# A graph layer on one core: 64-byte rows for the position table, biases folded into weights, the gate's skip half as a column

**Profile.** How to read it: one execution, slowest core, us unless ns; L and a number is a source line. 1 busy time by engine, 2 the same in 40 slices (tenths; PEclk the granted TensorE clock), 3 DMA queues, 4 the chain that set the end, 5 groups by cost and what they waited for, 6 DMA issues and landing times. The chain is left out here.

```text
span 4010.4 us, 82597 instructions
## 1 busy us (share of the span) xinstructions
PE 3191.2 (80%) x20349; PEld 2865.3 (71%) x20349; DVE 2954.1 (74%) x8073; ACT 1923.6 (48%) x4227; POOL 2377.7 (59%) x2687
## 2 busy tenths in 40 slices
PE   3777887576767777776776166599999999999999
PEld 2555665566756676765665144499999999999999
DVE  4656777455555565555556767699999999999998
ACT  2545665122212222221211155587777777777776
POOL 4656776555545555554551033477777777777775
PEclk9989999788888988888888598899999999999999
DMA  4999998344434443443441199633333333333442
GB/s 122 185 170 201 223 227 231 118 141 126 136 117 134 144 136 126 137 136 119 135 135 63 42 190 196 157 106 110 110 110 110 108 107 110 108 109 110 110 110 79
DMA packets 317926, 535.66 MB, mean 134 GB/s; under 512 B 72724, under 2 KB 141868, under 8 KB 317680
## 3 DMA queue, kind: packets, MB, share of 16 engines
q1 hardware_dynamic: 261428, 432.03, 40.4%
q0 software_dynamic: 56448, 103.06, 10.5%
HBM read 326.85 MB, written 208.03 MB: 133 GB/s over the span
## 5 line engine op out<-in xcount | busy, mean ns | idle before, releaser
L791 POOL DMA_INDIRECT at_kv<-kv_tab,at_idx x392 | 384.6, 981 | 558.6 <-DVE at_idx L814 434.4
L179 PE MATMUL at_psK<-mixks_high,at_xnT_low 128*128 128x384 f32 x784 | 330.0, 421 | 278.3 <-DVE at_z L838 225.4
L1437 POOL DMA_INDIRECT cb_ax<-run_tab,cb_last_edge x392 | 386.1, 985 | 134.2 <-issue 109.5
L797 POOL DMA_INDIRECT at_qd<-q_tab,at_idx x392 | 383.7, 979 | 119.5 <-issue 118.9
L998 ACT ACTIVATE at_ex<-at_z,minus_one 128x512 f32<-128x512 f32 x196 | 141.6, 723 | 555.9 <-DVE at_z L838 341.8
L960 PE MATMUL at_acc<-at_xn,at_phi 128*128 128x257 f32 x1568 | 388.4, 390 | 10.7 <-issue 10.7
L179 PEld LDWEIGHTS at_psK<-mixks_high,at_xnT_low 128*128 128x128 f32 x784 | 169.5, 216 | 307.2 <-DVE at_z L838 242.1
L834 DVE TENSOR_TENSOR at_skip<-at_psK,b_kvqs 128x256 f32<-128x256 f32 x196 | 82.7, 422 | 367.5 <-remote 237.6
L225 POOL DMA_INDIRECT pos_tab<-pj_pos x294 | 300.9, 1023 | 83.3 <-issue 76.9
L960 PEld LDWEIGHTS at_acc<-at_xn,at_phi 128*128 128x128 f32 x1568 | 301.8, 198 | 45.2 <-issue 9.2
L592 DVE TENSOR_TENSOR pj_pr<-pj_psP,b_kvqs 128x512 f32<-128x512 f32 (+1 forms) x392 | 190.9, 549 | 158.2 <-DMA q_tab<-pj_pr 157.2
(11 more groups left out here) (275 smaller groups left out, 11631.0 us busy)
## 6 DMA issues: line engine op xcount, KB each, us to landing
pj_x<-in_x_dram SPq DMA_DIRECT2D x98, 512.0 KB
kv_tab<-pj_pr SPq DMA_DIRECT2D x98, 512.0 KB
at_x<-in_x_dram SPq DMA_DIRECT2D x98, 512.0 KB
cb_x<-in_x_dram SPq DMA_DIRECT2D x196, 256.0 KB
out_dram<-cb_y SPq DMA_DIRECT2D x196, 256.0 KB
q_tab<-pj_pr SPq DMA_DIRECT2D x98, 256.0 KB
vj_tab<-at_vj SPq DMA_DIRECT2D x98, 256.0 KB
skip_tab<-at_skip SPq DMA_DIRECT2D x98, 256.0 KB
```

Source lines behind the costliest of these rows:

```text
L179: nc.tensor.matmul(out, lhs.low[cols], rhs.high[row], start=start, stop=False)
L791: nc.gpsimd.indirect_dma_start(out=kv[st.slot(6)][:, n, :], out_offset=None, in_=K.kv_tab[:, :], in_offset=bass.IndirectOffsetOnAxis(ap=id ...
L797: nc.gpsimd.indirect_dma_start(out=qd[st.slot(6)][:, n, :], out_offset=None, in_=K.q_tab[:, :], in_offset=bass.IndirectOffsetOnAxis(ap=idx ...
L1437: nc.gpsimd.indirect_dma_start(out=ax[st.slot(8)][:, n, 0, :], out_offset=None, in_=K.run_tab[:, :], in_offset=bass.IndirectOffsetOnAxis(a ...
```

**Timings so far.**

| what | value |
|---|---|
| median of 3 runs | 3998.84 us (3985.62 to 4006.73) |
| profiled execution, its own time | 4012.21 us |
| its span in the trace | 4010.4 us |
| busy: PE, DVE, ACT, POOL | 3191.2, 2954.1, 1923.6, 2377.7 us |
| scatters to `pos_tab` in project | from 58.9 to 676.6 us |
| scatters to `pos_tab` in aggregate | from 2290.7 to 2553.8 us |
| reads of `pos_tab` in combine | from 2569.8 us |

**Computes.**

```python
xn = layernorm(x)
m  = xn @ W_n2m.T                                   # 128 wide, 4 heads of 32
q, k, v = m @ Wq.T + bq, m @ Wk.T + bk, m @ Wv.T + bv
e  = (edge_attr @ W_edge.T) @ We.T
alpha = segment_softmax(sum(q[dst] * (k[src] + e)) * scale, dst)
out   = segment_sum((v[src] + e) * alpha, dst)
x_r   = m @ Wskip.T + bskip
beta  = sigmoid(concat([out, x_r, out - x_r]) @ Wbeta.T)
gnn   = (beta * x_r + (1 - beta) * out) @ W_m2n.T
# linear attention over all nodes, 8 heads of 32
q, k, v = phi(xn @ wq + bq), phi(xn @ wk + bk), xn @ wv + bv      # phi = elu + 1
mix = (q @ (k.T @ v) / (q @ k.sum(0) + 1e-6)) @ wo + bo           # per head
x = x + gnn + mix
return x + layernorm(x) @ ffn_weight.T + ffn_bias
```

**Modification.** The position table gets rows of 16 integers (64 bytes), of which the first counts, and the scatter writes whole rows; the initial fill moves to ScalarE's DMA queue and writes 16 times the bytes. In combine the bias matmuls of the query and the feed-forward product are left out: the bias of the query is folded into its weight, with the normalised x shifted by 1 (`stat` + 1), and that of the feed-forward layer likewise, with the centred x shifted by 1 when it is split. The skip half of the gate's dot product becomes a 129th column of the skip rows, computed in attend. Setup computes the folded weights.

```diff
+GW = C + 1
+LINE = 16
...
 def scatter_positions(...):
-            in_=pos[:, T + n:T + n + 1], in_offset=None, bounds_check=N - 1, oob_is_err=False,
+            in_=number[:, n, :], in_offset=None, bounds_check=N - 1, oob_is_err=False,
...
 # setup
-                sp.dma_start(K.pos_tab.rearrange("(p a) c -> p (a c)", p=POS_ROWS), no_edge[:]).then_inc(fills_out, 16)
+                nc.vector.memset(no_edge[:], E).then_inc(no_edge_set, 1)
+                act.wait_ge(no_edge_set, 1)
+                act.dma_start(K.pos_tab.rearrange("n c -> (n c)").rearrange("(p a) -> p a", p=P), no_edge[:]).then_inc(fills_out, 16)
...
+                    nc.vector.scalar_tensor_tensor(out=mixq_b[:, c, :], in0=q_mid[:], scalar=1.0 / D,
+                                                   in1=mixq[:, c, :], op0=ALU.mult, op1=ALU.add).then_inc(q_folded, 1)
...
 # project and aggregate, VectorE
-                        nc.vector.tensor_copy(pos[st.slot(4)][:], K.cols_at(K.pos_cols, st.j)).then_inc(pos_done, 1)
+                        nc.vector.tensor_copy(pos[st.slot(4)][:], K.cols_at(K.pos_cols, st.j, 0, T))
+                        nc.vector.tensor_copy(number[st.slot(4)][:, :, 0], K.cols_at(K.pos_cols, st.j, T, 2 * T)
+                                              ).then_inc(pos_done, 1)
...
 # attend
-                        skip[st.s][:, 2 * g:2 * g + 2, :], psK[:, :, D:D + C],
+                        skip[st.s][:, 2 * g:2 * g + 2, :], psK[:, :, D:D + GW],
...
-                                    mm = split_matmul(nc, psK[:, n, 0:D + C], xnT[mid.s], K.mixks, rows, (slice(None), c),
+                                    mm = split_matmul(nc, psK[:, n, 0:D + GW + 1], xnT[mid.s], K.mixks, rows, (slice(None), c),
...
 # combine: SyncE, GpSimd
-                            "(p t) c -> p (t c)", t=T)).then_inc(edge_in[slot // 2], 16)
+                            "(p t) c -> p t c", t=T)).then_inc(edge_in[slot // 2], 16)
...
+                        d.wait(pool, S["nm"])
+                        d.wait(pool, S["rs"])
+                        nc.gpsimd.tensor_tensor(mb[d.s][:], nm[d.s][:], rs[d.s][:], ALU.mult).then_inc(S["mb"], 1)
...
 # combine: VectorE
-                        out=gp[st.s][:, n, :], in0=ax[st.slot(8)][:, n, :, :].rearrange("p a c -> p (a c)"),
-                        in1=K.gate_w[:].rearrange("p a c -> p (a c)"), scale=1.0, scalar=0.0,
+                        out=gp[st.s][:, n, :], in0=ax[st.slot(8)][:, n, 0:GW], in1=K.gate_w[:], scale=1.0, scalar=0.0,
...
+                        nc.vector.tensor_scalar(nm[d.s][:], mv[d.s][:, :, 0], -1.0, None, ALU.mult).then_inc(S["nm"], 1)
...
-                        nc.vector.tensor_tensor(xmT[m.s].low[:], psM[:], xmT[m.s].high[:], ALU.subtract
-                                                ).then_inc(S["Ml"], 1)
+                        nc.vector.scalar_tensor_tensor(out=xmT[m.s].low[:], in0=psM[:], scalar=1.0,
+                                                       in1=xmT[m.s].high[:], op0=ALU.add, op1=ALU.subtract
+                                                       ).then_inc(S["Ml"], 1)
...
+                nc.vector.tensor_scalar(shifts, shifts, 1.0, None, ALU.add).then_inc(stat_shifted, 1)
...
 # combine: TensorE
-                        bias(psQ[q.s][:], 0)
...
-                        bias(psY[:], 2)
...
 # combine: ScalarE
-                        nc.scalar.copy(xmT[m.s].high[:], psM[:]).then_inc(S["Mh"], 1)
+                        nc.scalar.activation(xmT[m.s].high[:], psM[:], ACT.Identity, bias=K.one[:]
+                                             ).then_inc(S["Mh"], 1)
...
-                            nc.scalar.activation(xm[d.s][:, n, :], x1[d.slot(4)][:, n, :], ACT.Copy,
-                                                 scale=rs[d.s][:, n:n + 1]).then_inc(S["xm"], 1)
+                            nc.scalar.activation(xm[d.s][:, n, :], x1[d.slot(4)][:, n, :], ACT.Identity,
+                                                 scale=rs[d.s][:, n:n + 1], bias=mb[d.s][:, n:n + 1]
+                                                 ).then_inc(S["xm"], 1)
```

More of the change, by code:

```diff
@@ L55 @@
 WR = 3 * H + 1
-POS_ROWS = 125
+GW = C + 1
+LINE = 16
 EARLY = 3
 NOWHERE = 1 << 20
-assert N % POS_ROWS == 0
+assert N * LINE % P == 0
 assert N == E and C == P and NU <= P and DUP % T == 0
@@ L218, in slots, with scatter_positions @@
         return [self.sem(f"{name}{s}") for s in range(n)]
-def scatter_positions(nc, K, pos, tiles, semaphore):
+def scatter_positions(nc, K, pos, number, tiles, semaphore):
     for n in tiles:
@@ L245, in setup @@
         skipT = t.sb("skipT_nat", [P, C])
+        fused_s = t.sb("fused_s", [P, DC, GW + 1])
+        skip_gate = t.sb("skip_gate", [P, C])
+        gate_prod = t.sb("gate_prod", [P, DC + 1, C])
+        gate_sum = t.sb("gate_sum", [P, DC + 1])
         mixq, mixk = t.sb("mixq_nat", [P, DC, D]), t.sb("mixk_nat", [P, DC, D])
         b_k = t.sb("b_k", [P, D])
[L248 to L253, removed]
+        b_q = t.sb("b_q", [P, D])
+        q_mid = t.sb("q_mid", [P, D])
+        mixq_b = t.sb("mixq_b", [P, DC, D])
+        ffn_b = t.sb("ffn_b", [P, DC])
+        ffn_sum = t.sb("ffn_sum", [P, DC])
+        all_ones = t.sb("all_ones", [P, P])
+        b_rows = t.sb("b_rows", [P, D])
+        b_first = t.sb("b_first", [P, D])
+        b_second = t.sb("b_second", [P, D])
+        b_high = t.sb("b_high", [P, D], F32R)
+        b_round = t.sb("b_round", [P, D], F32R)
+        b_low = t.sb("b_low", [P, D])
         two_rows = t.sb("two_rows", [P, 1])
@@ L263, in setup @@
         keep = t.sb("keep", [NU, U])
-        no_edge = t.sb("no_edge", [POS_ROWS, N // POS_ROWS], I32)
+        no_edge = t.sb("no_edge", [P, N * LINE // P], I32)
         zero_row = t.sb("zero_row", [1, C])
@@ L280, in setup @@
         vec, dst_ready, rows_ready, parts = t.sems("setup_vec", "dst_ready", "rows_ready", "bias_parts")
+        no_edge_set = t.sem("no_edge_set")
         skip_nat, skip_done, edge_zero = t.sems("skip_turned", "skip_done", "edge_zero")
+        gates = t.sem("gate_parts")
+        ones_set, cols_copied, q_summed, q_folded = t.sems("all_ones_set", "cols_copied", "q_summed", "q_folded")
         sel_set, split, fills_set, edge_set, fills_out, n2m_copied, ffn_centred = t.sems(
@@ L303, in setup @@
             loads.append((tile[:], row_of(A[b]).to_broadcast([P, D])))
-        for n, b in enumerate(("L0_mix_bq", "L0_mix_bo", "L0_ffn_bias")):
-            loads.append((b_rows[:, n, :], row_of(A[b]).to_broadcast([P, D])))
+        for tile, b in ((b_q, "L0_mix_bq"), (b_rows, "L0_mix_bo")):
+            loads.append((tile[:], row_of(A[b]).to_broadcast([P, D])))
+        for c in range(DC):
+            loads.append((ffn_b[:, c:c + 1], A["L0_ffn_bias"][c * P:(c + 1) * P].rearrange("(p a) -> p a", a=1)))
         def units(v):
@@ L335, in _ @@
                 nc.gpsimd.memset(K.edgeT[:], 0.0).then_inc(edge_zero, 1)
+                nc.gpsimd.memset(all_ones[:], 1.0).then_inc(ones_set, 1)
+                nc.gpsimd.memset(K.one[:], 1.0).then_inc(ones_set, 1)
                 nc.gpsimd.memset(prev_i[:], -1).then_inc(edges_filled, 1)
@@ L407, in _ @@
                 dve.wait_ge(ffn_centred, 1)
-                nc.vector.tensor_scalar(ffn_less[:], ffn_mean[:], -1.0 / D, None, ALU.mult).then_inc(ffn_centred, 1)
+                nc.vector.scalar_tensor_tensor(out=ffn_sum[:], in0=ffn_mean[:], scalar=-1.0, in1=ffn_b[:],
+                                               op0=ALU.mult, op1=ALU.add).then_inc(ffn_centred, 1)
                 dve.wait_ge(ffn_centred, 2)
+                nc.vector.tensor_scalar(ffn_less[:], ffn_sum[:], 1.0 / D, None, ALU.mult).then_inc(ffn_centred, 1)
+                dve.wait_ge(ffn_centred, 3)
                 for o in range(DC):
@@ L417, in _ @@
                 nc.vector.tensor_copy(K.sel_m[:], sel_m[:])
-                nc.vector.tensor_scalar(b_rows[:, 0, :], b_rows[:, 0, :], 1.0, None, ALU.add).then_inc(parts, 1)
+                nc.vector.tensor_scalar(b_q[:], b_q[:], 1.0, None, ALU.add).then_inc(parts, 1)
                 dve.wait_ge(parts, 1)
+                dve.wait_ge(q_summed, 1)
+                nc.vector.scalar_tensor_tensor(out=q_mid[:], in0=psG[:, 0:D], scalar=-1.0, in1=b_q[:],
+                                               op0=ALU.mult, op1=ALU.add).then_inc(q_folded, 1)
+                dve.wait_ge(q_folded, 1)
+                for c in range(DC):
+                    nc.vector.scalar_tensor_tensor(out=mixq_b[:, c, :], in0=q_mid[:], scalar=1.0 / D,
+                                                   in1=mixq[:, c, :], op0=ALU.mult, op1=ALU.add).then_inc(q_folded, 1)
+                dve.wait_ge(q_folded, 1 + DC)
                 nc.vector.tensor_scalar(b_first[:], b_rows[:], K.ident[:, 0:1], None, ALU.mult)
@@ L431, in _ @@
                 dve.wait_ge(parts, 4)
-                nc.vector.tensor_tensor(K.b_parts[:], b_high[:], b_low[:], ALU.add).then_inc(parts, 1)
-                K.mixq.fill(nc, dve, mixq[:], split, 0)
```

(85 more changed lines are left out.)

23 lines of the change are left out of this document (12 added, 11 removed).

**Estimate beforehand.** It took combine as bound by full TensorE and VectorE, VectorE deciding after the change, and project's scatter as slowed by colliding small writes. Sum: 3999 - 35 - 75 - 15 + 10 + 5 = 3889 us, between 3800 and 3975 us.

**Effect.** The kernel now needs 3.0% less time.

The changed kernel takes 3862.81 us (median of 10 runs, 3841.93 to 3892.81) where the kernel before takes 3984.14 us in the same comparison: ratio 0.9704, 95% interval 0.9667 to 0.9742. The profiled execution has a span of 3848.8 us, 161.6 us shorter than the one shown of before. That is more than the 121.3 us between the medians: the trace of before is of an execution that took 28 us more than its kernel's median, that of after (3850.57 us) of one that took 12 us less.

What follows compares the result with a forecast made beforehand.

Steps and rivals of the forecast that it cites:

- Project at the rate of its own late, sparse part, 75 us less: In project, 64-byte rows end collisions of small writes: 128 MB at 238 GB/s is 538 us against about 618; 75 us counted.
- 15 us less in aggregate: In aggregate, the last column's scatter gets faster with 64-byte rows: 15 us less.
- Setup 10 us longer: Setup fills 3.2 MB instead of 0.2 MB: up to 16 us at 200 GB/s, partly hidden, so 10 us more.
- Combine 35 us shorter, with VectorE to decide it: In combine, TensorE loses two bias matmuls, VectorE then decides; about 0.19 us less in each of 196 half units, 35 us.
- VectorE's idle time would go: In combine, VectorE's 0.15 us of idle time per half unit of 7.19 us goes.
- The arithmetic inside combine: VectorE per half unit: gate 2 x 0.13 us less, small operation 0.16 more, low half 0.06 more, idle time gone; 0.19 less.
- The narrower gate: VectorE's gate in combine goes from 256 to 129 columns, twice a half unit: 2 x 0.13 us less at 1 ns a column.
- The new form of the low half: In combine, the low half of xm may cost VectorE some 0.06 us more in its new form.
- The new small operation: In combine, VectorE gains one small operation of about 0.16 us.
- TensorE down to some 6.3 us a half unit: In combine, two bias matmuls of about 480 ns each leave TensorE, so it needs some 6.3 us a half unit.
- TensorE slowed by a lower clock: In combine, TensorE granted 0.86 needs 7.3 us, 25 us more; without scatter gain, fill unhidden, about 4045 us; slower 0.08.
- Attend 5 us longer: In attend, two more columns cost 5 us more.

**Why the prediction was right about the total and wrong about some of its terms.**

The main cause of the measured gain is the spacing of the position table's entries. With 4-byte rows alone put back, the kernel took 4007.1 us instead of 3862.8; project, the first stage that scatters to the table, took 620 instead of 565 us, and aggregate, the second, 266 instead of 208. It is the spacing and not the size of the write: with entries 64 bytes apart of which only 4 bytes were written, project took 564.7 and aggregate 207.9 us, and with 32-byte rows 564.0 and 207.9. That entries in the same 32 bytes hold each other up fits all of these; which part of the path to memory does so, no run shows. The Trainium skill (DMA: Bandwidth & Descriptors, Specifications) says that transfers below 512 bytes make the DMA read, modify and write; writes of 4 and of 64 bytes are both below that size, so their equal times here do not tell whether that happens.

Step by step:

- *Project at the rate of its own late, sparse part, 75 us less.* The mechanism was right: 73.1 us less between the two traces, with 240 GB/s early where there were 185. The clue was that every unit moves the same bytes, while the nodes of a unit lie densest in the early ones (the reference draws `dst` as 50000 u^2, u evenly between 0 and 1). That the size fits is in part luck. The bytes of the whole stage at 238 GB/s gave 538 us, and these were set against 618 us, the length of the scatters, and not the stage's 637.9; against that, the same rate gives about 100 us. After the change the transfers no longer set the pace (DMA share 0.64): GpSimd, which issues the scatters, waited for no other engine in project, and the whole stage ran at 230 GB/s.
- *15 us less in aggregate.* The mechanism was right and the term mis-sized: 71.4 us between the traces, 58 us when the 4-byte rows were put back. The 15 us had no working behind them. That stage too was bound by its transfers (DMA share 0.92 at 189 GB/s, TensorE waiting 79.0 us of 250 for loads), so it is the loss of rate over the whole stage that counts: 256 GB/s after, with VectorE busy for 178.2 of 180 us.
- *Setup 10 us longer* for filling 3.2 MB. Measured 9.1 us between the two traces, but with the small fill put back setup was only 5.4 us shorter than with the large one. So the fill cost about half of the term, and the other 3.7 us came with the rest of the change.
- *Combine 35 us shorter, with VectorE to decide it.* VectorE did decide: the chain of work that ended last ran through TensorE's operations before (35% of the span, VectorE 0%) and through VectorE's after (24%, TensorE 0%). The step that failed is that VectorE's idle time would go: it rose from 0.15 to 0.54 us a half unit, and combine became 12.8 us longer. VectorE stood still for 4.1 us at each turn of its loop, 90.8 us in 22 stops, and TensorE waited for it. What takes the stop away is shown by moving the loop. With 48 memsets ahead of it and the loop itself untouched, the stops and the instruction packets went, combine took 1367.6 us and the kernel 3805.2 us; with 128 memsets both were back and combine took 1458.2 us. At each stop two packets of the instruction queue start, one at its beginning and one in its middle. So VectorE loads instructions anew at every turn, and whether it does depends on where the body lies. The body grew from 284 to 292 instructions, and the code ahead of it grew too; which of the two brought the stops, no run separates. The Trainium skill (Runtime: NRT & Kernel Launch, Instruction fetch mechanics) says that a taken branch to a page outside those held stops the engine until it is fetched; the packets in the stops agree, though they are of 8 KB, where the page tells of 16 KiB blocks. The Trainium skill (Perfetto Trace Analysis, The 4-stage abstract model) says that an instruction has 64 bytes; by that 128 of them fill one packet of 8 KB, and the return of the stop with 128 memsets agrees.
- *The arithmetic inside combine* was cautious, not wrong in kind. Without the stops a half unit takes 1200 us / 176 = 6.82 us, against 7.19 before and 7.00 in the sum, and combine was 73.0 us shorter than before, twice the term (0.19 us in each of 196 half units are 37 us, which the sum rounds to 35). The narrower gate gave 2 x 0.13 us as estimated. The new form of the low half, counted at 0.06 us more, cost nothing (623 ns, 625 before). The new small operation was counted at its 160 ns, but the next operation starts 70 ns after it, so it adds less than half of that.
- *TensorE down to some 6.3 us a half unit* counted both bias matmuls at 480 ns, the time that the query's is shown busy; the feed-forward product's was shown for 397 ns. And matmuls overlap: in the changed kernel the bias matmul that is left is shown for 0.47 us, and the next one starts 0.32 us after it. So two of them give about 0.6 us and not 0.96, by an estimate from these lines (start, duration in us). It did not change the outcome, as VectorE decided.

```profile
3044.40 0.47 PE L1654 MATMUL cb_psF<-b_parts,ones 128*128 128x512 f32 x1
3044.72 0.28 PE L180 MATMUL cb_psF<-G_high,cb_qnT_low 128*128 128x256 f32 x1
```

- *TensorE slowed by a lower clock* was the way to a slower kernel. It did not come: the granted clock in combine was 0.98, and 1.00 with the stops gone.
- *Attend 5 us longer.* Not to be read off one trace: see the last section.

That the total came out near is in part luck: the sum had 110 us less, the medians give 121, and two misses nearly cancel between the traces, 56 us more than forecast from aggregate and 48 us less from combine. The rest of the change, without the 64-byte rows, is a loss of 0.9% (0.5 to 1.2) as it stands; in combine the stops at the loop's turn cost 86 us (1453.4 against 1367.6), more than the 73 us that the folded biases and the narrower gate bring.

**What to carry to other kernels.**

When a stage moves the same bytes in every step and its rate still drifts, look at what the data sets: small scattered writes to neighbouring addresses can take a quarter of the rate of all other transfers while their own queue shows under 3% of the time; give each entry 32 bytes, the least that was enough here. Look also at what sets the pace once they are out of the way; a stage can give more than its share of the scattered entries. After any edit to a long hardware loop, look at the idle time of each engine at the turn and at the packets of the instruction queue: a few instructions more, in the loop or ahead of it, can cost microseconds per turn, and moving the body takes them away again. Read each stage's gain by itself, since a total that fits can be made of two misses.

**What the runs showed of the hardware that was not expected.**

- The stop at the loop's turn was 4.1 us, and 8 KB instruction packets were the only trace of it in the DMA view (0.2% of the engines' time). A body of the same 292 instructions ran without it 48 instructions further on.
- Entries 32 bytes apart were as free of each other as entries 64 bytes apart (project 564.0 and 564.8 us).
- Attend took 1453.8 to 1515.9 us in six executions with the same code for it (1492.3 in the kernel before), a spread of 62 us at a granted clock of 0.87 to 0.88. The other stages' differences were therefore read stage by stage here, and the 38.5 us that attend seems to have gained are not shown to come from the change.
- Small operations on VectorE overlap. In the timeline of the changed kernel (start, duration in us) operations of 0.15 us begin 0.06 to 0.07 us after one another:

```profile
3001.51 0.15 DVE L1602 TENSOR_SCALAR cb_ve<-cb_mv 128x2 f32<-128x2 f32 x1
3001.57 0.15 DVE L1604 TENSOR_SCALAR cb_nm<-cb_mv 128x2 f32<-128x2 f32 x1
3001.64 0.15 DVE L1607 TENSOR_SCALAR cb_ge<-cb_ge 128x2 f32<-128x2 f32 x1
```
